# Attention value products taken two steps at a time, with three steps of probabilities kept and the maxima products reordered

### Which function is being tuned?

```python
q, k, v = proj(Wq, bq), proj(Wk, bk), proj(Wv, bv)          # 16 heads of 8
scores = einsum('bhqd,bhkd->bhqk', q, k) / sqrt(8)
mask = einsum('hnqk,hn->hqk', decay ** abs(tq - tk), softmax(mix))
probs = softmax(scores * mask, axis=-1)
out = einsum('bhqk,bhkd->bhqd', probs, v)
x = x + out @ Wo.T + bo
x = x + gated_experts(layernorm(x))                         # 8 experts, 128 -> 512 -> 128
```

### What was edited?

`probs` holds 12 tiles (three steps) where it held 8, and ScalarE's wait before the exp of step t asks for the value products up to step t-3, where it asked for t-2. The value products of steps t-2 and t-1 run together at the end of every even step t; odd steps have none. The maxima products move within the step: those into A[0] for the next step run at the end of the step, ahead of the value products; the three small ones into the second half of A[1] run where those into A[0] were, between the first and the second score product; the last one into A[1] stays in the middle. The number of products, tiles and exps is the same, and so is the ring of three B banks.

```diff
--- before.py
+++ after.py
@@ -43,7 +43,7 @@
 HALF = 64
 STEPS = H * T
 LEAD = 8
-PROBS = 8
+PROBS = 12
 BRING = 3
 UNITS = NB * X * FC
 DOWN_LAG = 4
@@ -709,8 +709,8 @@
                 for c in range(BT):
                     if 0 <= t < STEPS:
                         e = SCORES[t] + c
-                        if c == 0 and t >= 2:
-                            act.wait_ge(pv_used, t - 1)
+                        if c == 0 and t >= 3:
+                            act.wait_ge(pv_used, t - 2)
                         act.wait_ge(b_made, e + 1)
                         act.activation(probs[:, (BT * t + c) % PROBS, :], B[e % BRING][:, :], ACT.Exp)\
                             .then_inc(b_used, 1)
@@ -814,17 +814,22 @@
                 a_product(A[0][:, QB:2 * QB], k, i, r, i ^ 1, 1, 0, QB)
                 a_product(A[0][:, 0:QB], k, i, r, steps_between_halves(i)[0], 0, 0, QB).then_inc(a_made, 1)
 
-            def a_second(m):
+            def a_own(m):
 
                 k, q = divmod(m, T)
                 i, r = divmod(q, BT)
                 if m >= 1:
                     pe.wait_ge(a_free, 3 * m)
-                a_product(A[1][:, 0:QB], k, i, r, steps_between_halves(i)[1], 0, 0, QB)
                 own = A[1][:, QB:2 * QB]
                 a_product(own[:, 0:256], k, i, r, i, 2, 256 * (1 - r // 2), 256)
                 a_product(own[:, 256:384], k, i, r, i, 3, P * (r ^ 1), P)
-                a_product(own[:, 384:512], k, i, r, i, PLAIN, P * r, P).then_inc(a_made, 1)
+                a_product(own[:, 384:512], k, i, r, i, PLAIN, P * r, P)
+
+            def a_second(m):
+
+                k, q = divmod(m, T)
+                i, r = divmod(q, BT)
+                a_product(A[1][:, 0:QB], k, i, r, steps_between_halves(i)[1], 0, 0, QB).then_inc(a_made, 1)
 
             def b_bank(e):
                 pe.wait_ge(b_used, e - BRING + 1)
@@ -913,6 +918,7 @@
                 mm.then_inc(rt_made, 1)
 
             pe.wait_ge(v_ready, NB)
+            a_first(0)
             for t in range(FIRST_STEP, LAST_STEP):
                 k, q = divmod(t, T)
                 i, r = divmod(q, BT)
@@ -951,7 +957,7 @@
                         pe.wait_ge(shifted[i], 16 * LV * (k + 1))
                     b_product(b_bank(SCORES[t])[:, :], k, i, r, first, 0, 0, QB).then_inc(b_made, 1)
                 if ahead:
-                    a_first(t + LEAD)
+                    a_own(t + LEAD)
                 if scores:
                     b_product(b_bank(SCORES[t] + 1)[:, :], k, i, r, i ^ 1, 1, 0, QB).then_inc(b_made, 1)
                     if r == 0:
@@ -966,7 +972,10 @@
                     turned(t, r, half_of(i))
                     around(t, k, i, r)
                     b_product(b_bank(SCORES[t] + 3)[:, :], k, i, r, second, 0, 0, QB).then_inc(b_made, 1)
-                if 0 <= t - 1 < STEPS:
+                if t + 1 + LEAD < STEPS:
+                    a_first(t + 1 + LEAD)
+                if t >= 2 and t % 2 == 0:
+                    accumulate(t - 2)
                     accumulate(t - 1)
 
             def split_product(bank, w_high, w_low, m_high, m_low, start, stop):
```

### What does the profiler show before the change?

The page is one execution under the profiler, slowest core; times in us unless marked ns, Lnnn a source line. Parts: engine busy times, 40 slices in busy tenths (PEclk is TensorE's granted clock), DMA queues, the critical chain, the costliest instruction groups (busy, mean ns, idle before and its releaser), DMA issues.

```text
span 1023.7 us, 19139 instructions
## 1 busy us (share of the span) xinstructions
PE 956.5 (93%) x6650; PEld 529.4 (52%) x6650; DVE 826.6 (81%) x1495; ACT 830.0 (81%) x1590; POOL 414.9 (41%) x569
## 2 busy tenths in 40 slices
PE   3479999999999999999999999999999999998998
PEld 1244444444444444444444444445444467786886
DVE  5387888888888888888888888889898567888875
ACT  5327989898888988898888988898787678888896
POOL 0363544444444544444444544444117312423222
PEclk9768999999999999999999999999999899999999
DMA  3763536352634526352635526355630020403050
GB/s 98 132 119 60 106 63 129 64 103 61 121 67 95 105 57 131 68 104 60 121 65 98 104 59 131 67 105 137 126 126 16 13 75 20 83 1 104 11 93 11
DMA packets 34656, 84.70 MB, mean 83 GB/s; under 512 B 10512, under 2 KB 19600, under 8 KB 28160
## 3 DMA queue, kind: packets, MB, share of 16 engines
q1 hardware_dynamic: 33112, 81.04, 38.3%
q10 hardware_dynamic: 1448, 2.45, 1.1%
HBM read 15.98 MB, written 1.11 MB: 17 GB/s over the span
## 4 chain that ended last, share of the span: by engine, by line
PE 67%; ACT 20%; DVE 4%; issue 4%; ACTq 2%; DMA 1%; POOL 1%; SPq 0%; POOLq 0%; DVEq 0%
PE PV L867 19%; PE B L834 16%; ACT probs L715 13%; PE A L801 10%; PE B L845 3%; ACT parts L605 3%; PE A L973 2%; PE A L974 2%; PE A L975 2%; PE B L975 2%; PE B L973 2%; PE B L974 2%; PE B L772 1%; PE B L942 1%; ACT usum L706 1%
## 5 line engine op out<-in xcount | busy, mean ns | idle before, releaser
L715 ACT ACTIVATE probs<-B 128x512 f32<-128x512 f32 x1024 | 533.4, 598 | 77.0 <-PE B L834 76.4
L1123 DVE TENSOR_REDUCE mx<-A 128x1 f32<-128x1024 f32 x256 | 313.5, 1225 | 120.6 <-PE A L801 119.0
L834 PE MATMUL B<-stageQ,stageK 50*128 50x512 f32 (+2 forms) x1280 | 371.3, 398 | 1.6 <-ACT probs L715 0.7
L801 PE MATMUL A<-stageK,stageQ 48*128 48x512 f32 (+2 forms) x1536 | 315.1, 381 | 6.0 <-DVE mx L1135 3.0
L834 PEld LDWEIGHTS B<-stageQ,stageK 50*128 50x128 f32 x1280 | 190.6, 193 | 172.9 <-ACT probs L715 108.9
L867 PE MATMUL PV<-probs,vh 128*32 128x512 f32 x2048 | 276.9, 613 | 0.0
L1130 DVE TENSOR_REDUCE mx<-A 128x1 f32<-128x896 f32 x256 | 276.6, 1081 | 0.0
L801 PEld LDWEIGHTS A<-stageK,stageQ 48*128 48x128 f32 x1536 | 191.3, 192 | 30.2 <-DVE mx L1135 6.6
L510 POOL CAST nmp<-nm 128x4 fp32r<-128x4 f32 x64 | 14.8, 232 | 329.4 <-DVE nm L1142 329.4
L845 PE MATMUL B<-ident,dm 64*128 64x64 f32 x512 | 122.2, 239 | 15.4 <-ACT nmT L698 9.9
L739 ACT ACTIVATE hH_t<-A,b1v 128x512 fp32r<-128x512 f32 x128 | 88.1, 688 | 22.9 <-PE B L975 12.6
(11 more groups left out here) (155 smaller groups left out, 969.6 us busy)
## 6 DMA issues: line engine op xcount, KB each, us to landing
stageK<-parts SPq DMA_DIRECT2D x62, 320.0 KB, 4.7
stageQ<-parts SPq DMA_DIRECT2D x63, 256.0 KB, 3.5
stageK<-parts SPq DMA_DIRECT2D x62, 160.0 KB, 5.7
stageQ<-parts SPq DMA_DIRECT2D x63, 128.0 KB, 3.5
stageQ<-nmT SPq DMA_DIRECT2D x256, 4.0 KB
parts<-in_w SPq DMA_DIRECT2D x2, 2048.0 KB, 9.5
stageQ<-parts SPq DMA_DIRECT2D x63, 64.0 KB, 3.1
gates_a<-scratch SPq DMA_DIRECT2D x2, 1536.0 KB, 14.4
```

Of the source, the lines that this page charges most:

```text
L715: act.activation(probs[:, (BT * t + c) % PROBS, :], B[e % BRING][:, :], ACT.Exp)\
L801: return pe.matmul(out_, query_rows(k, i, v, DOT, P * r, P), key_rows(k, j, v, DOT, c0, cn), start=True, stop=True, skip_group_check=True)
L834: return pe.matmul(out_, key_rows(k, j, v, SHIFTED, P * r, P), query_rows(k, i, v, SHIFTED, c0, cn), start=True, stop=True, skip_group_che ...
L1123: dve.tensor_reduce(mx[:, n % 2, r, 0:1], A[0][:, :], AX.X, ALU.max).then_inc(a_free, 1)
```

### How fast was the old version?

| what | before |
|---|---|
| time, median of 3 | 1026.64 us (1025.38 to 1027.23) |
| profiled execution, its time | 1025.57 us |
| profiled execution, its span | 1023.7 us |
| granted TensorE clock, mean | 0.973 |
| busy share: TensorE / VectorE / ScalarE | 93% / 81% / 81% |
| share of the chain that ended last: TensorE / ScalarE | 67% / 20% |
| of it: value products (line 867) / score products into B (line 834) / exp (line 715) | 19% / 16% / 13% |

### What was predicted before the run?

A loop through the three B banks was taken to pace TensorE: about 6.0 us for two steps, from 5.34; 0.66 us x 128 pairs, 84 us, cut by side work to 0.45 us a pair, 58 us, giving 1085 us (1043 to 1115).

### What happened to the run time?

The kernel now needs 16.1% more time.

| | before | after |
|---|---|---|
| time, median | 1026.01 us (1021.17 to 1027.23) | 1190.29 us (1186.64 to 1191.26) |
| ratio after / before, 95% interval | | 1.1605 (1.1559 to 1.165) |
| profiled execution, span | 1023.7 us | 1189.2 us |
| granted TensorE clock, mean | 0.973 | 0.884 |
| first to last value product, start to start | 742.7 us | 906.4 us |

The kernel is 16% slower, 164 us, and nearly all of it lies between the first and the last value product (906.4 - 742.7 = 163.7 us); what stands ahead of and behind that stretch took 281.0 us before and 282.8 us after. The forecast was 1085 us, with 1115 us as the upper end.

A forecast was written before the change was run, and what follows sets the result against it.

The forecast's parts named there:

- side work: ScalarE's other work in attention: part falls into its new idle time, cutting 0.66 us a pair to 0.45.
- What sets the pace: Attention, plain step: a loop through the three B banks, 2.67 us a step, paces TensorE, which is busy nearly always.
- The longer loop: Attention, two plain steps: about 6.0 us where it was 5.34; 84 us plain, taken as 58 us.
- Which loop: Attention: the binding loop runs through the three B banks and ScalarE's exps, about 6.0 us for two steps.
- The clock: Attention stage: the forecast's sum has no term for a lower TensorE clock.
- The rival of the prediction: Attention: loop does not bind after reordering; saved drain and fill, 0.34 us x 128, give 983 us; faster 0.13.
- fill: Ahead of one value-product group in two: 0.1 us, counted by the rival beside the 0.24 us drain.

### Why was the prediction wrong?

The prediction said: 1085 us, because the value products of two steps in a row lengthen the loop through the three B banks from 5.34 to about 6.0 us for two plain steps, with side work taking some of that back, 58 us in all. The change took 1190.29 us instead of 1026.01, outside the range of 1043 to 1115 us. **The main cause of the 164 us is the value products standing together once in two steps: with that alone, in the kernel before, the time was 1176.16 us, against 1026.72 for the kernel before next to it.** It acts in two ways, and the forecast had one of them.

- *What sets the pace (right).* The prediction held that TensorE, busy nearly all the time, is paced by bank hand-overs. Leaving out half of VectorE's maxima and half of ScalarE's exps in the kernel before shortened a plain step from 2.67 to 2.46 us, though TensorE's work was the same; so the hand-overs were worth 0.21 us of a step.
- *The longer loop (right in size).* Two plain steps were put at about 6.0 us; they took 5.92 at full clock. The lengthening, with side work, was priced at 58 us, 0.45 us for each of the 128 pairs. A least-squares fit of the length of the pairs, with a term for each of the eight places in a head and one for the time at the lower clock, gives 50.3 us a head at full clock where the kernel before took 46.1: 67 us over 16 heads, 0.52 us a pair.
- *Which loop (incomplete).* The prediction named the three B banks and ScalarE. The last waits in the pair are on VectorE's reductions: a bank of maxima is filled again only when VectorE has read it, and the maxima products for the next step now stand ahead of the value products. The two loops are nearly equal: with half of the maxima left out a plain pair took 5.72 us, with half of the exps left out as well 5.14. The moved products add little here: with the pairing alone a plain pair took 5.89 us.
- *The clock (the step that failed).* Every duration of the sum was taken at full clock, as the stage before had run at 1.00, and no term was given to a lower one. In the changed kernel the granted clock of the stage is 0.87: by turns 2.4 and 1.2 GHz, about 237 us at the lower level where the kernel before had 19. Pairs at the same place in a head took 6.33 us at a granted clock of 1.00 and 8.65 at 0.70, and sixteen value products 1.92 us at the upper level and 3.64 at the lower. The same fit prices a us at the lower level at 0.455 us; for 218 us more of it that is 99 us, more than the loops cost. (67 and 99 make 166, where 163.7 was measured; taken over all pairs the fit gives 0.478 us and 49.9 us a head, so 104 and 61 us.)
- *That the clock costs this much (shown in part).* Doing four maxima products of each step twice in the changed kernel, which only adds work and lengthened a plain pair to 6.23 us, raised the mean granted clock from 0.884 to 0.927, and the median fell by 12 us to 1178.23 (1175.73 to 1189.26, against 1186.64 to 1191.26). The rest of the price rests on the pairs compared above, not on a run that gives the whole clock back with all work in place.
- *The rival of the prediction, a faster kernel by saved drains (fell).* It put 0.34 us a pair on them: 0.24 us for a wait, where its 28.0 us over 123 waits make 0.23, and 0.1 us of fill, which stands in no row. Something like it was saved, as sixteen value products in a row took 1.92 us and two groups of eight 1.06 us each, but not on the whole. With half of the maxima and exps left out, the changed order (with its moved maxima products) took 5.14 us for two plain steps and the old one 4.91. In the kernel before, the weight loads of a group of value products waited 0.23 us each time. The Trainium skill, "TensorEngine Tiling (Array Packing)", section "Key Properties", says that a change of tiling mode drains TensorE. Such a wait ahead of each group agrees with that.
- *The reordering of the maxima products.* With it alone the kernel took 1075.82 us at an undisturbed clock: a plain step went from 2.67 to 2.90 us, since two products more stand between the step's last score product and the next one.

What makes the clock fall is settled only so far. In the changed kernel it fell 57 times between the first and the last value products, each time in the last 2.1 us ahead of a group of value products, at the end of the stretch without any, or in the first 0.4 us of the group. It is not the stretch of score products as such, nor sixteen value products in a row: with half of the maxima and exps left out and four maxima products of each step done twice, the same order ran at 1.00, though its pairs were longer (a plain one 5.49 us) than without the repeats (5.14 us), where the stage ran at 0.97. It is not a long stop either: between 100 and 760 us the longest gap without a matmul in the changed kernel was 0.41 us, and 0.46 us in the kernel before, which ran at 1.00. Nor does the time without any matmul in that window sort the runs: 22 us in the one with half of the maxima and exps left out and the repeats, at 1.00, and 11 us in the one with half of the maxima left out, at 0.83 there (the ends of matmuls are modelled). What is shown is that more products in the stretch bring the clock back; whether the length, the number or the place of small waits in it brings the clock down was not taken apart.

The granted clock here goes up and down between its two levels, 0.87 over the stage. The Trainium skill, "TensorE: Matmul & The Clock Gate", section "A second HAM failure mode: psum-queue depth-cycling" (HAM is its word for what gates this clock), tells of another kernel in which brief idling between groups of matmuls, as PSUM banks are cycled through, made the clock go up and down between half and full rate. This trace agrees in the up and down; that brief idling is its cause here is not shown.

### What carries over to other kernels?

Before work on one engine is bunched, follow the loop through its smallest ring of buffers: here three banks held 1.6 us of exp, and ScalarE then stood idle for another 1.64 us in every plain pair. Where such a change makes TensorE stop and go, give the clock a term of its own in the sum, as a lower level can cost more than the longer loops (about 100 us against 61 to 67 here). To tell the two apart, compare pairs of the same kind at different granted clocks, and fill the stretch with products done twice.

### What did the hardware show that was not expected?

A stage can lose 13% of its granted TensorE clock while the records show TensorE busy for 97% of it (849.77 of 880 us); before, at 98% (692.47 of 710 us), it kept all of it. And with 1024 products more the median of the changed kernel fell by 12 us, as the mean clock rose from 0.884 to 0.927.
